# Attention softmax: the subtraction of the maximum moves from VectorE into the bias of ScalarE's exponential

**Profile.** One profiled execution on the slowest core, in us unless ns is written; L12 is line 12 of the kernel. 1 busy time (PEld: TensorE's weight loads), 2 busy tenths in 40 slices (PEclk: granted clock), 3 DMA queues, 4 the chain that ended last, 5 costly groups with the idle time before them and its releaser, 6 DMA issues.

```text
span 245.4 us, 4463 instructions
## 1 busy us (share of the span) xinstructions
PE 219.0 (89%) x1466; PEld 178.2 (73%) x1467; DVE 160.4 (65%) x349; ACT 115.1 (47%) x211; POOL 97.0 (40%) x127
## 2 busy tenths in 40 slices
PE   0999979999999999999999999999999999998100
PEld 0876556667667668889986667899999999998100
DVE  6453859886887956438969998655555555555254
ACT  2445457647565576627649600334333333333142
POOL 3162118854234425271048100065556456331252
PEclk9999999999999999999999999999999999999755
DMA  6915999455015760010012100012121222200194
GB/s 177 258 58 154 287 350 328 121 188 179 0 31 183 239 213 0 19 40 2 0 43 67 43 0 0 3 57 85 64 68 73 61 75 66 58 0 0 32 278 140
DMA packets 19202, 24.79 MB, mean 101 GB/s; under 512 B 2543, under 2 KB 16399, under 8 KB 19184
## 3 DMA queue, kind: packets, MB, share of 16 engines
q1 hardware_dynamic: 16784, 19.04, 25.3%
q0 software_dynamic: 2400, 5.51, 7.4%
HBM read 20.87 MB, written 4.59 MB: 104 GB/s over the span
## 4 chain that ended last, share of the span: by engine, by line
PE 82%; DMA 9%; DVE 3%; SPq 2%; issue 1%; ACT 1%; POOL 1%; DVEq 0%; POOLq 0%
PE ps L750 17%; PE ps L554 15%; PE ps L690 11%; PE ps L718 9%; PE ps L773 9%; PE ps L624 5%; PE ps L599 3%; PE ps L640 3%; PE ps L660 3%; DMA x_all<-in_x 3%; DMA kv_room<-in_ctx,best_at 3%; DMA wg_sb<-expert_rows 2%; PE ps L613 1%; SPq L397 1%; PE ps L673 1%
## 5 line engine op out<-in xcount | busy, mean ns | idle before, releaser
L527 POOL DMA_INDIRECT expert_rows<-y_sb,put_at x21 | 21.1, 1006 | 54.9 <-DVE y_sb L1522 54.9
L1506 DVE TENSOR_TENSOR hid<-ps,g_silu 128x352 f32<-128x352 f32 x21 | 11.0, 525 | 20.0 <-PE ps L750 20.0
L718 PE MATMUL ps<-swd_sb,ctx_sb 128*112 128x256 f32 (+1 forms) x96 | 23.6, 392 | 0.0
L1406 DVE TENSOR_REDUCE logit_max<-ps 112x8 f32<-112x896 f32 x16 | 17.4, 1087 | 6.9 <-PE ps L624 6.7
L1072 ACT ACTIVATE attn_both<-ps 112x896 f32<-112x896 f32 (+2 forms) x22 | 16.7, 780 | 9.4 <-PE ps L554 9.4
L718 PEld LDWEIGHTS ps<-swd_sb,ctx_sb 128*112 128x112 f32 (+1 forms) x96 | 15.7, 176 | 7.4 <-issue 4.5
L1072 ACT ACTIVATE hidT_hi<-ps 128x384 fp32r<-128x384 f32 x21 | 10.3, 492 | 22.0 <-PE ps L554 22.0
L1177 ACT ACTIVATE g_silu<-ps 128x352 f32<-128x352 f32 x21 | 9.8, 464 | 23.1 <-PE ps L750 23.1
L520 POOL DMA_INDIRECT xg<-normed_tokens,get_at x12 | 12.1, 1009 | 17.3 <-DVE get_at L1501 13.9
L1407 DVE TENSOR_TENSOR attn_both<-ps,logit_max 112x896 f32<-112x896 f32 x16 | 17.5, 1091 | 0.5
L1515 DVE TENSOR_TENSOR hidT_lo<-ps,hidT_hi 128x384 fp32r<-128x384 f32 x21 | 11.7, 558 | 8.5 <-ACT hidT_hi L1072 8.5
(11 more groups left out here) (180 smaller groups left out, 557.4 us busy)
## 6 DMA issues: line engine op xcount, KB each, us to landing
wg_sb<-in_L_ffn_wg SPq DMA_DIRECT2D x8, 352.0 KB
wu_sb<-in_L_ffn_wu SPq DMA_DIRECT2D x8, 352.0 KB
ctx_sb<-in_ctx SPq DMA_DIRECT2D x8, 256.0 KB
wd_sb<-in_L_ffn_wd SPq DMA_DIRECT2D x8, 256.0 KB
wg_sb<-expert_rows SPq DMA_DIRECT2D x8, 224.0 KB, 4.8
ctx_sb<-in_ctx SPq DMA_DIRECT2D x8, 119.0 KB
normed_tokens<-xn SPq DMA_DIRECT2D x8, 112.0 KB, 3.3
out<-xn SPq DMA_DIRECT2D x8, 112.0 KB, 2.2
```

What stands on the lines that cost most here:

```text
L527: pool.indirect_dma_start(out=y_dram[:, :], out_offset=bass.IndirectOffsetOnAxis(ap=put_at[:, i:i + 1], axis=0), in_=y_sb[i % RING][:, :], ...
L718: last = mm(bank(DOWN_BANK[b % len(DOWN_BANK)], L, D), shT[at, c, b * L:(b + 1) * L], swd_sb[at, c, :], start=c == 0, stop=c == SC - 1, ti ...
L1406: link(V.tensor_reduce(lm, part, AX_X, ALU.max))
```

**Timings so far.**

| what | us |
|---|---|
| time, median of three runs (248.27 to 249.38) | 248.86 |
| the profiled execution's own time | 247.16 |
| its span in the trace | 245.4 |
| TensorE busy in the span | 219.0 (89%) |
| VectorE busy | 160.4 (65%) |
| ScalarE busy | 115.1 (47%) |
| GpSimd busy | 97.0 (40%) |

**Task.**

```python
scores = einsum('bld,bmd->blm', qp, kv)          # qp = layernorm(x) @ Wq.T, kv: 375 rows
mem = take_along_axis(kv, argmax(scores)[..., None], axis=1)
mk, mv = split(einsum('bld,ed->ble', mem, Wkv), 2)
logits = einsum('bhld,bmd->bhlm', qh, mk) * scale
attn = softmax(logits, axis=-1)
out = einsum('bhlm,bmd->bhld', attn, mv)         # then @ Wc.T, added to x
# then: x + routed experts(layernorm(x)) + shared expert(layernorm(x))
```

**Change tried.** VectorE's `shift` now only writes the maximum, negated. ScalarE's `exps` reads the logits from PSUM and takes one exponential per head, 112 x 112, with the negated maximum as a bias per token; it waits until the transposes of the sequence before have read the probabilities, and VectorE's next maximum waits until the exponentials have been taken. The fixed lists of steps of TensorE, ScalarE, VectorE and GpSimd are in a new order; the steps in them are the same.

```diff
             def exps(b, ec):
                 act.wait_ge(shifted[ec], b + 1)
-                pr = probs[:, ec * H // DC:(ec + 1) * H // DC, :].rearrange("p s m -> p (s m)")
-                nc.scalar.activation(pr, pr, ACT.Exp).then_inc(probs_ready[ec], 1)
+                if b >= 1:
+                    act.wait_ge(probsT_ps[ec], b)
+                for h in range(ec * H // DC, (ec + 1) * H // DC):
+                    last = nc.scalar.activation(probs[:, h, :], logits_ps[:, h // HPG, h % HPG, :], ACT.Exp,
+                                                bias=logit_max[:, h:h + 1])
+                last.then_inc(probs_ready[ec], 1)
...
                 dve.wait_ge(logit_ps[ec], b + 1)
                 if b >= 1:
-                    dve.wait_ge(probsT_ps[ec], b)
+                    dve.wait_ge(probs_ready[ec], b)
...
-                link(V.tensor_reduce(lm, part, AX_X, ALU.max))
-                V.tensor_tensor(probs[:, ec * n:(ec + 1) * n, :].rearrange("p (a h) m -> p a h m", a=RG), part,
-                                lm.unsqueeze(3).broadcast_to([L, RG, HPG, L]), ALU.subtract).then_inc(shifted[ec], 1)
+                V.tensor_reduce(lm, part, AX_X, ALU.max, negate=True).then_inc(shifted[ec], 1)
```

The start of TensorE's list, and a stretch of it in the middle, as examples of the new orders:

```diff
             pe.wait_ge(wq_landed, 16)
+            tokens_transpose(0)
             transpose_square(M0, wq_sb)
-            tokens_transpose(0)
             tokens_transpose(1)
-            ctx_transpose(0, 1)
             queries(0, 0)
             queries(0, 1)
             queries(1, 0)
             ctx_transpose(0, 0)
+            ctx_transpose(0, 1)
             queries(1, 1)
...
             heads_transpose(2)
-            attend(3, 1)
+            pe.wait_ge(x2_ready, 2)
+            ctx_transpose(7, 1)
+            pe.wait_ge(probsT_sb[1], 4)
             logits(4, 1)
             pe.wait_ge(headsT_sb, 3)
             normed_transpose(1)
-            pe.wait_ge(kvT_sb[1], 7)
-            project(2)
-            attend(3, 0)
+            pe.wait_ge(probsT_sb[0], 4)
+            logits(4, 0)
             pe.wait_ge(hnT_sb, 2)
             best_transpose(5)
-            scores(6)
+            attend(3, 0)
+            attend(3, 1)
```

More of the change, by code:

```diff
@@ L492, in _ @@
             gather_best(2)
+            split_shared(0)
             gather_best(3)
-            split_shared(0)
+            split_shared(1)
             gather_best(4)
-            split_shared(1)
             norm2(0)
@@ L500, in _ @@
             norm2(1)
+            gather_best(6)
             split_tokens(1)
             norm2(2)
-            gather_best(6)
+            gather_best(7)
             split_tokens(2)
-            gather_best(7)
             norm2(3)
@@ L510, in _ @@
             norm2(5)
+            split_tokens(5)
             norm2(6)
-            split_tokens(5)
             norm2(7)
@@ L803, in _ @@
             best_transpose(0)
+            pe.wait_ge(best_at_ready, 2)
+            ctx_transpose(2, 0)
             pe.wait_ge(kvT_sb[1], 3)
             ctx_transpose(3, 1)
-            pe.wait_ge(best_at_ready, 2)
-            ctx_transpose(2, 0)
             keys_values(0)
             scores(2)
-            logits(0, 0)
             queries(2, 1)
+            pe.wait_ge(kv_sb, 1)
+            best_transpose(1)
             pe.wait_ge(best_at_ready, 3)
             ctx_transpose(3, 0)
-            pe.wait_ge(kvT_sb[1], 4)
-            ctx_transpose(4, 1)
-            best_transpose(1)
+            logits(0, 0)
             pe.wait_ge(q_sb, 6)
             logits(0, 1)
+            keys_values(1)
             scores(3)
-            keys_values(1)
+            ctx_transpose(4, 1)
             probs_transpose(0, 0)
@@ L823, in _ @@
             best_transpose(2)
-            pe.wait_ge(kvT_sb[1], 5)
-            ctx_transpose(5, 1)
             probs_transpose(0, 1)
-            pe.wait_ge(probsT_sb[0], 1)
-            logits(1, 0)
+            pe.wait_ge(best_at_ready, 4)
+            ctx_transpose(4, 0)
             pe.wait_ge(w_T, 4)
             attend(0, 0)
-            pe.wait_ge(best_at_ready, 4)
-            ctx_transpose(4, 0)
-            pe.wait_ge(probsT_sb[1], 1)
+            logits(1, 0)
+            attend(0, 1)
             logits(1, 1)
-            attend(0, 1)
             keys_values(2)
             scores(4)
-            probs_transpose(1, 0)
             pe.wait_ge(kv_sb, 3)
             attended_transpose(0)
+            probs_transpose(1, 0)
+            ctx_transpose(5, 1)
+            heads_transpose(0)
             probs_transpose(1, 1)
@@ L843, in _ @@
             logits(2, 0)
-            heads_transpose(0)
+            attend(1, 0)
+            pe.wait_ge(headsT_sb, 1)
+            best_transpose(3)
+            attend(1, 1)
             pe.wait_ge(best_at_ready, 5)
             ctx_transpose(5, 0)
-            attend(1, 1)
             logits(2, 1)
-            pe.wait_ge(headsT_sb, 1)
-            best_transpose(3)
-            attend(1, 0)
+            keys_values(3)
             pe.wait_ge(kvT_sb[1], 6)
             project(0)
-            probs_transpose(2, 0)
-            keys_values(3)
             scores(5)
@@ L859, in _ @@
             probs_transpose(2, 1)
[L860 to L863, removed]
+            pe.wait_ge(x2_ready, 1)
+            ctx_transpose(6, 1)
+            probs_transpose(2, 0)
             heads_transpose(1)
@@ L866, in _ @@
             logits(3, 1)
+            attend(2, 1)
             pe.wait_ge(headsT_sb, 2)
             normed_transpose(0)
-            pe.wait_ge(x2_ready, 1)
+            pe.wait_ge(probsT_sb[0], 3)
+            logits(3, 0)
+            pe.wait_ge(kvT_sb[1], 7)
             project(1)
-            pe.wait_ge(hnT_sb, 1)
+            gate(0)
             best_transpose(4)
-            attend(2, 1)
-            gate(0)
+            pe.wait_ge(best_at_ready, 6)
+            ctx_transpose(6, 0)
             attend(2, 0)
             keys_values(4)
+            probs_transpose(3, 1)
             probs_transpose(3, 0)
-            pe.wait_ge(x2_ready, 2)
-            ctx_transpose(6, 1)
-            probs_transpose(3, 1)
             pe.wait_ge(kv_sb, 5)
             attended_transpose(2)
-            pe.wait_ge(probsT_sb[0], 4)
-            logits(4, 0)
+            scores(6)
             heads_transpose(2)
-            attend(3, 1)
+            pe.wait_ge(x2_ready, 2)
+            ctx_transpose(7, 1)
+            pe.wait_ge(probsT_sb[1], 4)
             logits(4, 1)
@@ L889, in _ @@
             normed_transpose(1)
-            pe.wait_ge(kvT_sb[1], 7)
-            project(2)
-            attend(3, 0)
+            pe.wait_ge(probsT_sb[0], 4)
+            logits(4, 0)
             pe.wait_ge(hnT_sb, 2)
             best_transpose(5)
-            scores(6)
+            attend(3, 0)
+            attend(3, 1)
             keys_values(5)
-            probs_transpose(4, 0)
-            pe.wait_ge(avT_sb, 4)
-            gate(1)
+            pe.wait_ge(best_at_ready, 7)
+            ctx_transpose(7, 0)
+            pe.wait_ge(kvT_sb[1], 8)
+            project(2)
             probs_transpose(4, 1)
@@ L902, in _ @@
             attended_transpose(3)
[L903 to L908, removed]
+            probs_transpose(4, 0)
+            gate(1)
             heads_transpose(3)
@@ L911, in _ @@
             logits(5, 1)
+            attend(4, 0)
             pe.wait_ge(headsT_sb, 4)
             normed_transpose(2)
[L914 to L917, removed]
+            logits(5, 0)
             pe.wait_ge(hnT_sb, 3)
@@ L920, in _ @@
             scores(7)
+            attend(4, 1)
             keys_values(6)
             probs_transpose(5, 1)
-            pe.wait_ge(avT_sb, 5)
-            gate(2)
+            pe.wait_ge(x2_ready, 3)
+            project(3)
             probs_transpose(5, 0)
@@ L929, in _ @@
             logits(6, 1)
-            attend(5, 1)
+            gate(2)
             heads_transpose(4)
@@ L935, in _ @@
             normed_transpose(3)
+            attend(5, 1)
             attend(5, 0)
+            pe.wait_ge(hnT_sb, 4)
+            best_transpose(7)
             pe.wait_ge(x2_ready, 4)
             project(4)
-            pe.wait_ge(hnT_sb, 4)
-            best_transpose(7)
             probs_transpose(6, 1)
@@ L946, in _ @@
             shared_up(0, 0)
+            probs_transpose(6, 0)
             pe.wait_ge(kv_sb, 8)
             attended_transpose(5)
[L949 to L953, removed]
             pe.wait_ge(sh_silu_ready, 1)
             shared_up(1, 0)
-            pe.wait_ge(probsT_sb[0], 7)
+            gate(3)
+            heads_transpose(5)
+            attend(6, 0)
             logits(7, 0)
+            attend(6, 1)
+            pe.wait_ge(headsT_sb, 6)
+            normed_transpose(4)
+            logits(7, 1)
+            pe.wait_ge(hnT_sb, 5)
+            attended_transpose(6)
             pe.wait_ge(x2_ready, 5)
             project(5)
-            normed_transpose(4)
-            attend(6, 0)
-            attend(6, 1)
```

(191 more changed lines are left out.)

**Predicted.** TensorE was taken to bound the kernel where the change acts; a path sum near zero, with perhaps 1 us won by the new orders and up to 1 us lost at the start, gave 248.5 us, between 245.8 and 252.5.

**Outcome.** Change in run time: +1.8%.

The kernel after took 252.80 us (median of four runs, 251.54 to 253.36) against 248.56 us for the kernel before beside it (247.33 to 249.38): the ratio is 1.0178, with a 95% interval from 1.0125 to 1.0231. It became slower by 4.24 us.

The account below looks back on a forecast made before the run.

Parts of the forecast that it names:

- TensorE bounds the stretch: Attention, about 33 us to the softmax's end: waits run between TensorE groups; from 50 to 80 us TensorE is busy 30.00 us.
- The sizes: Softmax, 50 to 80 us: eight exponentials at most 2.2 us for 0.95; VectorE falls to about 18 us, ScalarE rises to about 25.
- From the logits to the probabilities: Softmax path: 1.09 + 1.09 + 0.95 = 3.1 us becomes at most 1.09 + 2.2 = 3.3 us, no change.
- Neither VectorE nor ScalarE reaches TensorE's 30 us: 50 to 80 us: VectorE and ScalarE trade places, both below TensorE's 30 us, so the sum on the path is near zero.
- The slower side: ScalarE's PSUM copies behind 2.2 us exponentials hold TensorE some 0.25 us per half, 4 us in all: 252.5 us; slower's chance 0.30.
- The new orders win perhaps 1 us and lose up to 1 us at the start: Small gaps: perhaps 1 us won; start: up to 1 us lost, first tokens' transposes standing ahead of the square weight's.

**Why the prediction was wrong.**

The prediction gave 248.5 us in a range up to 252.5, with no change as the mechanism; 252.80 us was measured, with a ratio of 1.0178 (1.0125 to 1.0231).

The main cause of the measured outcome is the number of exponentials. Eight of 112 columns took ScalarE 2.06 us per half of a sequence where one of 896 columns took about 1 us. With the orders of before, eight cost 253.45 us and one cost 247.09 us, all else on VectorE and TensorE alike; with the new orders one brought the ratio to before from 1.0178 to 1.0035 (0.9989 to 1.0081).

- *TensorE bounds the stretch.* Right for the kernel before, and the reason that lightening VectorE gives nothing: with the subtraction gone and a single exponential, the old orders took 1.0000 of the time before (0.9975 to 1.0024), though VectorE fell from 24.31 to 18.33 us in the 30 us from 50 to 80.
- *The sizes: at most 2.2 us for eight exponentials, VectorE down to about 18 us and ScalarE up to about 25 us in that stretch.* Right: 2.06 to 2.13 us a half through the seventh sequence, 17.30 and 24.29 us. By the Trainium skill ("ScalarE: Activation LUTs", section "What ACT_TABLE_LOAD costs") an activation with a per-partition bias takes about 280 ns and 0.833 ns per column, and neighbours overlap by about 93 ns: an estimate of 373 ns for 112 columns and 1,026 ns for 896. The traces agree roughly, with 403 and 1,007 ns a row; the starts lay 236 ns apart where the Trainium skill's figures make an estimate of 280.
- *From the logits to the probabilities the path goes from 3.1 to at most 3.3 us: no change.* This step failed. Over the eight halves of the fourth to seventh sequences the mean, from the start of the maximum to the end of the exponentials, rose from 3.5 to 4.0 us, and with the new softmax alone in the old orders to 5.1 us. The sum 1.09 + 2.2 is the path of one half alone. Before, VectorE worked on one half while ScalarE took the other's 0.95 us; now both halves' exponentials stand in one queue, 2.06 us each with copies between them. In the kernel after, a half's maximum was ready at 67.34 us and its exponentials started at 69.14 and ended at 71.27: 5.0 us from the start of the maximum, not 3.3.
- *Neither VectorE nor ScalarE reaches TensorE's 30 us, so the sum on the path is near zero.* This is the step that decided the miss. ScalarE at 24 of 30 us is below TensorE, and TensorE still stopped for it: from 30 to 115 us its weight loads waited 3.7 us and its matmuls 2.2 us for exponentials, where before neither waited for one. TensorE takes its list in order, so it is each step's moment that counts, not the sum over 30 us.
- *The slower side: behind exponentials of 2.2 us the later copies hold TensorE for 0.25 us per half, 4 us in all, 252.5 us.* This came true in size: 4.24 us over 16 halves is 0.265 us per half. That was luck: no row gave the 0.25 us, and with the new softmax in the old orders the loss was 5.97 us. Its mechanism is at most part of it. With a single exponential and copies that nothing uses filling ScalarE to the same 24.45 of 30 us, the time was 250.77 us, ratio 1.0139 (1.0041 to 1.0236); but from the sixth sequence's scores on, that trace lost 0.8 us against the one without the copies, where the kernel after lost 2.8. The rest, by inference, goes with waiting for the probabilities; these are single traces, and how the two divide over the whole stage is open.
- *The new orders win perhaps 1 us and lose up to 1 us at the start.* With one exponential they came to 1.0035, which can't be told from nothing; with eight, 1.0178 against 1.0239 in the old orders, and those intervals overlap. At the start nothing shows: the third sequence's scores began between 22.4 and 23.6 us in four traces of the new orders and between 22.9 and 23.4 us in three of the old ones. The new orders do depend on the short VectorE step: with the old subtraction put back they took 251.10 us, ratio 1.0141 (1.0061 to 1.0221), and two of TensorE's weight loads waited 2.3 us for keys and values that stood behind two halves' subtractions on VectorE.

**What to carry to other kernels.**

Moving work off an engine pays only if the critical engine's list waits for that engine: here 17.5 us less on VectorE gave nothing. Where the chain of waits shows TensorE alone, first find such a wait. Before a bias per head replaces a subtraction, count the instructions it forces: eight small activations cost twice the one wide one (2.06 and 1.01 us), on the engine that also empties PSUM; where one shift per row can serve all heads of a half, one wide activation takes the bias at no such price. The shift is then the largest logit of all eight heads, so the exponentials of a head whose logits lie far below it become very small; no run here tries such inputs. For an engine that feeds an in-order list, a busy share below 100% is not slack: ask what stands ahead of each result in its queue.

**What the runs showed that was not expected.**

VectorE's 17.5 us were removed (old orders, one exponential), and TensorE's rank counts at 115 us moved by 0.01 us; from the second sequence on, each group of logits started within 0.02 us of where it did before. So in these two traces TensorE's own chain set its starts to within hundredths, and a delay can be placed by comparing such landmarks. But two traces can also differ where their kernels do not: with the new orders the first logits, ahead of every exponential, started at 27.07 us in one and at 28.73 us in another. And an order can be slow with one form of the softmax and not with another: the new orders lost 1.4% with the old softmax, and with the subtraction in the bias of a single exponential their ratio to before was 1.0035 (0.9989 to 1.0081). With eight small exponentials neither order was good, 1.0178 for the new ones and 1.0239 for the old.
